# Attention on eight cores: GpSimd waits, norm work, projection pieces and the layer split in other places of the order

## The edit

Five places in the order of the work are other ones; every computed value stays the same.

- GpSimd's local product with i = 3 (the longest, 128x1024) waits until VectorE has made the softmax inputs of the period before.
- In a period after a feed-forward, GpSimd's gain and power of the norm come after the first tile's weighted values, no longer ahead of them.
- The plan of pieces for the next period: without a feed-forward, most pieces come a step earlier, two in a step; after a feed-forward, t3 and t5 to t7 come a step later, the last three at step 12, which is the next period's step 0.
- The second part of VectorE's centring (sum of squares and variance) comes after the selected products, no longer ahead of them.
- The split of the next layer's weights comes after step 0 (ScalarE) and after step 1 (VectorE), no longer ahead of step 0.

```diff
-STEPS_NEXT_H = {"h0": 5, "h1": 5, "k": 7, "q0": 7, "q1": 8, "t0": 8, "t1": 9, "t2": 9, "t3": 10, "t4": 10, "t5": 10, "t6": 11, "t7": 11}
-STEPS_AFTER_FFN = {"h0": 7, "h1": 7, "k": 8, "q0": 8, "q1": 9, "t0": 9, "t1": 10, "t2": 10, "t3": 10, "t4": 11, "t5": 11, "t6": 11, "t7": 11}
+STEPS_NEXT_H = {"h0": 5, "h1": 5, "k": 6, "q0": 7, "q1": 7, "t0": 8, "t1": 8, "t2": 9, "t3": 9, "t4": 10, "t5": 10, "t6": 11, "t7": 11}
+STEPS_AFTER_FFN = {"h0": 7, "h1": 7, "k": 8, "q0": 8, "q1": 9, "t0": 9, "t1": 10, "t2": 10, "t3": 11, "t4": 11, "t5": 12, "t6": 12, "t7": 12}
...
 # GpSimd, local_scores
                         if i >= 2:
                             pool.wait_ge(m["local_ready"], gi * (BLK + 1) + i - 1)
+                        if i == BLK - 1:
+                            pool.wait_ge(m["ex_in"], gi)
...
 # GpSimd, weighted_values
-                    if has_ffn(gi - 1) and gi + 2 < GIS:
-                        attention_deviation((gi - 1) // GROUPS + BATCH)
                     if units_after:
                         pool.wait_ge(m["local_ready"], (gi + 2) * (BLK + 1))
                     for j in range(0, TILES, 1 if units_after else 2):
+                        if j == 1 and has_ffn(gi - 1) and gi + 2 < GIS:
+                            attention_deviation((gi - 1) // GROUPS + BATCH)
...
 # ScalarE, order of the steps
                     for k in range(UNITS):
+                        step(gi, k)
                         if k == 0 and gi % PER_LAYER == PER_LAYER - 1 and gi + 1 < GIS:
                             layer(layer_of(gi) + 1)
                             if layer_of(gi) == FFN_EVERY:
                                 ffn_weights(1)
-                        step(gi, k)
...
 # VectorE, step
                     for p in at_step(gi, k - 1):
                         if normed(p):
-                            centre(st.x[image_of(p.gi)][:], [1, 2])
+                            centre(st.x[image_of(p.gi)][:], [1])
...
                     if three:
                         selected_products(*three, 1)
+                    for p in at_step(gi, k - 1):
+                        if normed(p):
+                            centre(st.x[image_of(p.gi)][:], [2])
+                    if three:
                         selected_scores(*three)
...
 # VectorE, order of the steps
                     for k in range(UNITS):
-                        if k == 0 and gi % PER_LAYER == PER_LAYER - 1 and gi + 1 < GIS:
+                        step(gi, k)
+                        if k == 1 and gi % PER_LAYER == PER_LAYER - 1 and gi + 1 < GIS:
                             layer(layer_of(gi) + 1)
                             if layer_of(gi) == FFN_EVERY:
                                 ffn_weights(1)
-                        step(gi, k)
```

## The computation

```python
kc, vc = kb.mean(3), vb.mean(3)                 # means over blocks of 4 tokens
pc = msoftmax(q @ kc * scale, blk_end <= t)     # compressed attention
oc = pc @ vc
top = top_k(where(not_own, pc, -1), 1)          # one selected block beside the own one
of = msoftmax(q @ k[own, top] * scale) @ v[own, top]
ow = msoftmax(q @ k[t-1, t] * scale) @ v[t-1, t]   # window of 2
o = g0 * oc + g1 * of + g2 * ow                 # g = sigmoid(x @ Wg)
x = x + o @ Wo
# after layers 1 and 3:
h = layernorm(x); x = x + leaky(h @ W1 + b1) @ W2 + b2
```

## Where the time went without the edit

| | |
|---|---|
| median of three runs | 1187.3 us (1186.04 to 1190.63) |
| profiled execution's own time | 1190.73 us |
| its span, slowest core (core 0) | 1189.0 us |
| spans of the eight cores | 1174.0 to 1189.0 us |
| granted clock of core 0, of the others | 0.934, 0.945 to 0.953 |
| busy: TensorE, VectorE, ScalarE, GpSimd | 88%, 73%, 68%, 55% |

### One profiled run, no edit

The page is one execution under the profiler, slowest core; times in us unless marked ns, Lnnn a source line. Parts: engine busy times, 40 slices in busy tenths (PEclk is TensorE's granted clock), DMA queues, the critical chain, the costliest instruction groups (busy, mean ns, idle before and its releaser), DMA issues. The chain is left out here.

```text
span 1189.0 us, 22525 instructions; the slowest of 8 cores (1174.0 to 1189.0 us)
## 1 busy us (share of the span) xinstructions
PE 1043.1 (88%) x7452; PEld 894.8 (75%) x7548; DVE 867.3 (73%) x1576; ACT 804.8 (68%) x2522; POOL 651.2 (55%) x801
## 2 busy tenths in 40 slices
PE   4499999999999999799998999999999998808998
PEld 3388888888888888689877888888888877704543
DVE  4344877887788778877897677877977787686754
ACT  3358787768877887577865785778777877304554
POOL 2332585767576667654947476666665767341000
PEclk9689999989999999999998997999999999558999
DMA  3132032203220422022201331032112220000000
GB/s 84 36 85 57 21 89 72 49 7 91 53 49 6 93 69 52 3 67 60 59 13 23 79 90 31 14 82 61 42 29 70 68 77 1 9 0 19 5 5 10
DMA packets 39490, 54.52 MB, mean 46 GB/s; under 512 B 11280, under 2 KB 29136, under 8 KB 39248
## 3 DMA queue, kind: packets, MB, share of 16 engines
q1 hardware_dynamic: 39216, 52.78, 18.6%
q10 hardware_dynamic: 160, 0.30, 0.1%
HBM read 5.85 MB, written 1.05 MB: 6 GB/s over the span
## 5 line engine op out<-in xcount | busy, mean ns | idle before, releaser
L1158 PE MATMUL bank<-kv_part,pick 128*128 128x256 f32 x1536 | 254.4, 303 | 3.9 <-DVE k_selected L1329 3.2
L1426 DVE TENSOR_REDUCE o_tok<-v_prod 128x128 f32<-128x512 f32 (+2 forms) x124 | 184.4, 1508 | 45.9 <-POOL v_prod L795 45.6
L1158 PEld LDWEIGHTS bank<-kv_part,pick 128*128 128x128 f32 x1536 | 207.2, 196 | 13.4 <-issue 5.2
L1137 PEld LDWEIGHTS bank<-v_block_mean,prob_t 128*128 128x128 f32 x1536 | 197.2, 198 | 24.6 <-issue 21.5
L1137 PE MATMUL bank<-v_block_mean,prob_t 128*128 128x34 f32 x1536 | 199.4, 276 | 11.0 <-ACT prob_t L921 10.1
L921 ACT ACTIVATE prob_t<-bank 128x512 f32<-128x512 f32 x192 | 114.8, 598 | 98.9 <-PE bank L1107 98.1
L598 POOL TENSOR_TENSOR v_prod<-v_sel,exps 128x512 f32<-128x512 f32 x124 | 134.0, 1081 | 75.9 <-DVE o_tok L1426 57.7
L1329 DVE TENSOR_TENSOR k_selected<-bank,tok_queries 128x256 f32<-128x256 f32 x256 | 104.4, 418 | 93.0 <-ACT v_sel L832 92.7
L1316 DVE TENSOR_REDUCE c_scores<-bank 128x2 f32<-128x512 f32 (+1 forms) x192 | 131.8, 686 | 19.3 <-PE bank L1088 13.7
L832 ACT ACTIVATE v_sel<-bank 128x256 f32<-128x256 f32 x256 | 97.3, 380 | 70.0 <-PE bank L1158 69.5
L753 POOL TENSOR_TENSOR v_prod<-tok_queries,tok_keys 128x256 f32<-128x256 f32 (+1 forms) x64 | 105.1, 1657 | 46.6 <-DVE f_scores L1305 45.3
(11 more groups left out here) (283 smaller groups left out, 2197.7 us busy)
## 6 DMA issues: line engine op xcount, KB each, us to landing
q_stack<-q_parts SPq DMA_DIRECT2D x256, 128.0 KB, 2.3
k_stack<-k_part SPq DMA_DIRECT2D x256, 32.0 KB, 1.9
prev_keys<-tok_keys SPq DMA_DIRECT2D x32, 63.5 KB
prev_values<-tok_values_gates SPq DMA_DIRECT2D x32, 63.5 KB
w_in<-attn_w SPq DMA_DIRECT2D x4, 396.0 KB, 3.6
q_parts<-moe_w SPq DMA_DIRECT2D x1, 1024.0 KB, 6.6
conv_w_raw<-conv_w SPq DMA_DIRECT2D x2, 288.0 KB, 4.8
tokens_dram<-tokens SPq DMA_DIRECT2D x2, 256.0 KB, 2.1
```

The source lines that it names most:

```text
L1137: last = mm(PV[:, i * VW:(i + 1) * VW], prob_t[k % 2][:, tile_cols(f * len(tiles) + i)], vc[g][:, f, head, :], start=f == 0, stop=f == nk - 1)
L1158: last = mm(GA[n % 2][:, t * 2 * GD:(t + 1) * 2 * GD], pick[k % 2][:, tile_cols(f * len(tiles) + j - tiles[0])], cols, start=f == 0 and a ...
L1426: v.tensor_reduce(o_tok[:, j, :], src.rearrange("p c n -> p n c"), X_AXIS, ALU.add).then_inc(m["o_ready"], 1)
```

## A guess before measuring

TensorE, busy 88% of the attention span, was taken as the bound, so only its gaps and the clock after them could be won. The terms 11 - 4 + 2 = 9 us, shaved to 7.5, gave 1179.8 us, range 1169 to 1191.

## On the chip

The kernel now needs 2.5% less time.

| | before | after |
|---|---|---|
| median | 1187.63 us (1186.04 to 1190.63) | 1157.01 us (1156.61 to 1160.91) |
| ratio, 95% interval | | 0.975 (0.9724 to 0.9776) |
| profiled execution's own time | 1190.73 us | 1160.91 us |
| its span, slowest core | 1189.0 us (core 0) | 1159.2 us (core 6) |
| spans of the eight cores | 1174.0 to 1189.0 us | 1146.8 to 1159.2 us |

Some executions, of the unchanged kernel too, are a few per cent longer at a lower clock of one die; the medians count them, the ratios and their intervals leave them out, and gains in us are worked out from the ratios. The lines of the kernel after are two to six higher than those of before.

The account below looks back on a forecast made before the run.

Parts of the forecast that it names:

- the main term: Two periods after a feed-forward: norm work behind GpSimd's first value tile brings h 2.4 us earlier; 5.6 us each, 11 both.
- touch engines with idle time there: Held local product and later split of the next layer's weights: their engines have idle time, so nothing was credited.
- the stall at the gather: TensorE's gather before h, after a feed-forward: about 1.2 us less stall, as the selected products precede the variance.
- the clock: In the 10 us after TensorE's gap before h, at 0.66: about 3.4 us more lost, 2 credited per period.
- GpSimd spends its idle time on it: After a feed-forward, GpSimd computes the first value tile while otherwise idle for the centring; h some 2.4 us earlier.
- The cost of the late tokens: After a feed-forward, last three token pieces come about 5.5 us later against 3.4 slack; 2.1 us per period, 4 both.
- The pieces: Two token pieces per step, not three: about a third of 12.0 us bank waits, 4 us, removed; 2 credited.
- The layer split: Next layer's weights split later, on engines with idle time there: credited with nothing.

## Review

### Why the prediction was wrong

I forecast 1179.8 us with a range down to 1169; the kernel took 1157.0. The direction was right largely by luck: the main term gave nothing that can be told from none, and two parts that were credited with nothing made most of the gain.

**The main cause was credited with nothing.** The prediction said that the held local product and the later layer split "touch engines with idle time there". VectorE had none to spare (9.72 of the 10 us from 360 to 370 us were busy): in the odd periods its softmax inputs ran beside GpSimd's longest product, and one small instruction of them was recorded at 2.1 to 2.2 us instead of 0.16 to 0.17, until the product ended. The kernel before with the held product alone measured a ratio of 0.9868 (0.9811 to 0.9925); with all of the change but the held product it measured 0.9914 (0.989 to 0.9939). So this one wait gives about 16 of the 30.6 us alone, with an interval from 9 to 22, and about 19 within the change (0.9914 less 0.975), and is the largest part. With the held product, the earlier pieces of the periods without a feed-forward and the later layer split, and nothing else, the kernel measured 0.976, so these three make nearly all of the 0.975.

The traces show where the hold acts. With it alone, from one score maximum to the next and on the mean of the eight cores, step 3 of the eight odd periods became 15.8 us shorter in all, as much as the two copies and the scale lost (24.2 us per core before, 8.3 with the hold). In step 4 of these periods 5.9 us went back, most of it where, in five periods, the norm's product h now runs beside GpSimd and takes 1.0 us longer. Another 3.2 us went back in the first three steps of periods 8, 10 and 11; why is open. The whole attention became 10.8 us shorter in these two executions, and the span 12.7.

The Trainium skill has the rule on the page "SBUF — State Buffer", section "Who interferes with whom": VectorE's second pair of SBUF ports is GpSimd's only one, a copy or a scale in a two-port mode, or an instruction with two SBUF inputs, needs it (the latter only beside a GpSimd instruction that reads SBUF), and whichever comes second blocks until the first has finished. The trace agrees: in period 5 the copy ended at 362.03 us and GpSimd's product at 361.98; h, with two SBUF inputs, took 1.68 us beside the product and 0.68 without.

**The main term did not come.** I expected the normed tokens h 2.4 us earlier in each period after a feed-forward, as GpSimd's gain and power come behind its first value tile, and with the stall at the gather and the clock 11 us in all. GpSimd's part of it alone, with the later pieces of those periods, measured 0.9992 (0.9961 to 1.0024); the whole of it, VectorE's order of the centring too, moved the kernel that had all other parts from 0.976 to 0.975, inside the intervals. The failing step is "GpSimd spends its idle time on it": the first tile could not start in that idle time, because it also waits for VectorE's last local sum. In the trace after it began at 484.40 us, behind 3.90 us of idling, part of which the gain had used before. The gain then followed at 487.60 and the power at 488.83, VectorE waited 1.09 us for the power, and h itself took 1.56 us beside GpSimd's next tile instead of 0.83. From step 6's score maxima to the h transposes it is 10.6 us, where it was 10.9, so 0.3 us earlier and not 2.4; the gap at TensorE is 4.67 us instead of 3.97. TensorE's stall at the gather did shrink, from 1.59 to 0.43 us (it was 1.36 with GpSimd's part alone).

**The cost of the late tokens was overstated.** I charged 4 us for the last tokens after a feed-forward, which I took to come 5.5 us later. Counted from step 6 of the same period, GpSimd's low values began 43.1 us after it instead of 40.4, so 2.7 us later. The first compressed product stood 3.6 us behind the block means; it did not wait for them. The first two steps of the next period became 1.1 and 0.7 us longer together in the two places, where I charged 4 for both. Against this, the last step of the period, with fewer pieces in it, became 1.7 and 1.6 us shorter (from one score maximum to the next, mean of the cores), which I had not counted.

**The pieces were right in kind and too small.** I credited 2 us for two token pieces per step instead of three. TensorE's waits for their banks fell from 12.0 us in 17 to 5.9 in 9 with the earlier pieces of the periods without a feed-forward alone, and to 3.5 in 7 with the whole change. These pieces alone measured 0.9937, some 7.5 us.

**The layer split** I also credited with nothing. With the split of the next layer's weights moved off its place between two periods, and the held product and the pieces already there, the ratio went from 0.982 to 0.976, about 7 us. The direct part is small: a TensorE wait of 1.61 us at the largest of its three places, ahead of period 11. At that wait or just behind it each of the eight cores had 3.4 or 6.8 us at half clock with the held product and the pieces, and none with the split moved as well. The size is less sure than the sign, since 3.0 of the 8.5 us between the profiled executions lie behind the attention, where nothing was changed.

### What to carry to other kernels

A short instruction with a few durations far above its median may be a blocked one and not a slow one. Here such time counted as busy, so no list of waits showed it, and what it delayed was found one step later on another engine. Compare an instruction's shortest, median and longest time before calling an engine free, and look which instruction of the other engine ends when it ends. A moved instruction's start is set by all of its waits, so list them all before spending the idle time of its engine.

### What the runs showed of the hardware that was not expected

- VectorE's copies and scales of 8 to 32 elements per partition stood 2.1 to 2.4 us beside one GpSimd product of 2.4 us, until 0.03 to 0.05 us behind its end, and a reduction did not: one of 128x768 that ran beside the same product after the change took 0.94 us, as it did without it before.
- At gaps of 1.6 us on TensorE, or just behind them, the granted clock fell to half, the lower of its two levels (1.2 of 2.4 GHz), on some cores and not on others. From period 1 to the last score maximum 40.3 us per core were at half clock before and 16.2 after, while the busy share of TensorE stayed at 88%.
